# A fused two-layer cross-attention kernel: last batch rebuilt by quarters, opening work reordered

## The edit

Opening. The splits `Wh`/`Wl` move ahead of the first constants on VectorE; half of the `Vz` fill and one half of `Kz1` are filled on ScalarE at the start, the other half of `Kz1` after the first M; the first high part of G moves behind the maxima of step 1; one of the two first maxima is spread by VectorE instead of GpSimd; on PE the maxima of step 1 move behind the first scores and shift. The `scatter` copy goes (the matrix is used in f32 as loaded), and the splits `WOh`/`WOl` move ahead of the normalisation that waits for a DMA.

End. W_out of the last batch is accumulated in PSUM on top of y; the second half is done in two quarters of 256 tokens. The mask is applied to the raw outputs ahead of W_out, by GpSimd for the first half, by VectorE (out of PSUM) for the second. The reciprocal is spread in f32, without a split. `Y` is not written for the last batch. The final scaling and store are in two halves.

```diff
 # VectorE, opening
-            dve.memset(Vz[:], 0.0).then_inc(zeroed_dve, 1)
+            dve.memset(Vz[:, 0], 0.0).then_inc(zeroed_dve, 1)
+            dve.wait_ge(qk_in, 16)
+            dve.tensor_copy(Wh[:], WQKV[:, 0:2, :]).then_inc(wh_ready, 1)
+            dve.wait_ge(wh_ready, 1)
+            dve.tensor_tensor(Wl[:], WQKV[:, 0:2, :], as32(Wh[:]), ALU.subtract).then_inc(wh_ready, 1)
...
-                    high_g(at)
                     maxima(At(0), 0)
+                    dve.wait_ge(mx_taken, 2)
+                    widen(At(0), 0, 1)
                     high_g(following(at))
                     narrow_first_k(1)
...
                 maxima(at, 1)
                 if not back:
+                    high_g(START)
                     ...
                     evict_first_v(0)
-                    dve.tensor_copy(Wh[:], WQKV[:, 0:2, :]).then_inc(setup, 1)
-                    dve.wait_ge(setup, 5)
-                    dve.tensor_tensor(Wl[:], WQKV[:, 0:2, :], as32(Wh[:]), ALU.subtract).then_inc(setup, 1)
...
                 layer0(at, "PM")
+                if at.b() == 0:
+                    (WOh, WOl: the four lines below)
                 normalise(at, 0)
                 ...
                     maxima(following(at), 0)
-                if at.b() == 0:
-                    dve.wait_ge(consts_in, 16)
-                    dve.tensor_copy(scatter[:], third[:, C:5 * C].rearrange("p (n m) -> p n m", n=4)).then_inc(setup, 1)
-                    dve.wait_ge(wo_in, 16)
-                    nc.vector.tensor_copy(WOh[:], WO[:]).then_inc(wo_high, 1)
-                    dve.wait_ge(wo_high, 1)
-                    nc.vector.tensor_tensor(WOl[:], WO[:], as32(WOh[:]), ALU.subtract).then_inc(wo_rest, 1)
 # ScalarE, opening
-            nc.scalar.copy(Kz1[:], zero[:, :, None].to_broadcast([C, HR, T])).then_inc(zeroed_act, 1)
+            nc.scalar.copy(Vz[:, 1], zero[...].to_broadcast([C, NC, HP, 2, D])).then_inc(zeroed_act, 1)
+            nc.scalar.copy(Kz1[:, 0:2], zero[:, :, None].to_broadcast([C, 2, T])).then_inc(zeroed_act, 1)
...
                 layer0(at, "M")
+                if not back:
+                    nc.scalar.copy(Kz1[:, 2:4], zero[:, :, None].to_broadcast([C, 2, T])).then_inc(zeroed_act, 1)
 # TensorE, opening
                     front(at, "k1")
-                    may_max(At(0), 1)
-                    max_scores(At(0), 1)
...
                     shift(at, s)
                     if not back and s == 0:
+                        may_max(at, 1)
+                        max_scores(at, 1)
                         first_values(1)
 # GpSimd, last batch, between spread_max(at, 2) and spread_max(at, 3)
+                pool.wait_ge(last_mask_in, 16)
+                past(pool, raw_out, at, 2, 0, 1)
+                nc.gpsimd.tensor_tensor(On[:, 0], On[:, 0], last_mask[:, 0:HALF], ALU.mult).then_inc(masked_first, 1)
 # TensorE, end
-                    broadcast(before(LAST), 1, LAST)
-                    last_product(1)
+                    end = before(LAST)
+                    last_first(end)        # W_out x first half, f32, onto y0
+                    last_broadcast()       # f32 scatter x rc -> MX[0]
+                    last_y(end)            # y1 in two quarters of 256 tokens, bank of y1 and MX[1]
+                    last_second(end, 0)    # W_out x one quarter, f32, onto it
+                    last_second(end, 1)
...
-                        else:
+                        elif name != "y1" or more:
                             layer0(at, name)
-                    if is_last(at) and s + 1 == NQ:
-                        last_product(0)
                     outputs(at, s)
 # VectorE, end
-                    norm(before(LAST))
-                    recips(before(LAST), 1)
-                    last_recips()
-                    masked(LAST, last_R, 0)
-                    last_normalise()
-                    last_added(0)
-                    masked(LAST, last_R, 1)
-                    last_added(1)
+                    end = before(LAST)
+                    norm(end)
+                    last_masked(end)       # On[:, 1] = PVb * mask
+                    recips(end, 1)
+                    last_sum(take(dve, end, "y0")[:], slice(0, HALF))   # PSUM + bo * mask -> last_R
+                    last_normalise(0)      # On[:, 1] quarter *= MX[0] quarter
+                    last_normalise(1)
+                    last_bn(0, 1)
+                    last_bn(1, 1)
+                    dve.wait_ge(last_part, 1)
+                    last_sum(last_home(0), slice(HALF, HALF + QT))
+                    last_bn(2, 2)
+                    dve.wait_ge(last_part, 2)
+                    last_sum(last_home(1), slice(HALF + QT, T))
+                    last_bn(3, 3)
                     norm(LAST)
-                    scale_out(LAST)
+                    last_scale(0)
+                    last_scale(1)
```

More of the change, by code:

```diff
@@ L37 @@
 BACK = ["wo0", "wo1"]
-END = ["wo0", "rb1", "wo1"]
 OUTS = {"V0": 2, "V1": 2}
 FIRST = 3 * C + 2 * D + CH + 2 * CH + HR + 5
-THIRD = C + 4 * C + 4
+THIRD = C + 4 * C
+QT = HALF // 2
 def names_of(b):
@@ L48, in names_of @@
     if b == B:
-        return END
+        return []
     return [name for name in ORDER if not (b == 0 and name in BACK) and not (b == B - 1 and name in FRONT)
@@ L86, in program @@
         gather = third[:, 0:C].rearrange("p (n m) -> p n m", n=4)
-        lower = third[:, 5 * C:5 * C + 1]
-        scatter = sb("scatter", [C, 4, C], F32R)
+        scatter = third[:, C:5 * C].rearrange("p (n m) -> p n m", n=4)
         WO = sb("WO", [C, C])
@@ L128, in program @@
         kept = nc.dram_tensor("kept", (2 * C, 2 * CH), F32, kind="Internal").ap()
-        rch, rcs = sb("rch", [C, 2 * CH], F32R), sb("rcs", [C, 2 * CH], F32R)
         On = sb("On", [C, 2, HALF])
@@ L132, in program @@
         R = sb("R", [C, T])
-        maskb = sb("maskb", [C, T])
-        stats, last_stats = sb("stats", [C, 2, 6]), sb("last_stats", [C, 2, 6])
+        maskb, last_mask = sb("maskb", [C, T]), sb("last_mask", [C, T])
+        stats, last_stats = sb("stats", [C, 2, 6]), sb("last_stats", [C, 4, 6])
         mv = sb("mv", [C, 2])
@@ L152, in program @@
         wo_in = sem("wo_in")
-        setup = sem("setup")
+        setup, wh_ready = sem("setup"), sem("wh_ready")
         setup_pool = sem("setup_pool")
@@ L176, in program @@
         normalised = sem("normalised")
-        rden_done, rc_high, rc_split = sem("rden_done"), sem("rc_high"), sem("rc_split")
+        rden_done = sem("rden_done")
+        last_mask_in, masked_first = sem("last_mask_in"), sem("masked_first")
+        last_pv, last_raw, last_rb, last_norm = sem("last_pv"), sem("last_raw"), sem("last_rb"), sem("last_norm")
+        last_part, last_added = sem("last_part"), sem("last_added")
         wo_high, wo_rest = sem("wo_high"), sem("wo_rest")
@@ L235, in program, with last_home @@
         START, LAST = At(-1), At(B)
+        def last_home(k):
+            return misc[uses[B - 1, "y1"][0]][:, 0:QT] if k == 0 else MX[1][:, 0:QT]
         def nxt(at):
@@ L290, in split_g @@
         def split_g(eng, at, j):
-            past(eng, g_high, at, 1, 1, 1)
+            eng.wait_ge(g_high, 2 if at.b() < 0 else 1 if at.b() == 0 else at.b(2))
             n, cols = nxt(at), slice(HALF * j, HALF * j + HALF)
@@ L349, in body @@
                     store(LAST)
-                    past(sp, normed, LAST, 1, 0, 0)
-                    sp.dma_start(out[B - 1], last_R).then_inc(stored, 16)
+                    for j in range(2):
+                        past(sp, normed, LAST, 1, 0, j)
+                        cols = slice(HALF * j, HALF * j + HALF)
+                        sp.dma_start(out[B - 1][:, cols], last_R[:, cols]).then_inc(stored, 16)
                     return
@@ L369, in body @@
                     if at.b() == 0:
-                        sp.wait_ge(zeroed_act, 1)
+                        sp.wait_ge(zeroed_act, 3)
                     past(sp, cast_k, at, 2, 1, 2)
@@ L389, in body @@
                         sp.dma_start(Qz[n][h::HR, h, :], qs[h::HR, :]).then_inc(q_spread[n], 16)
-                if back:
+                if back and not is_last(at):
                     evicted(sp, at, "wo1")
                     load_mask(at.b())
+                if at.b() == 1:
+                    sp.dma_start(last_mask[:], mask[B - 1].to_broadcast([C, T])).then_inc(last_mask_in, 16)
                 if has_front(at):
@@ L396, in _ @@
             batches(body)
-            sp.wait_ge(stored, 16 * B)
+            sp.wait_ge(stored, 16 * (B + 1))
         @block.gpsimd
@@ L412, in spread_max @@
                 n = NQ * at.par + s
-                for r in range(RG):
+                for r in range(1 if at.b() == 0 and s == 0 else RG):
                     past(pool, mx_taken, at, 2 * NQ, 0, 2 * s + r + 1)
@@ L429, in split_od, with mask_first @@
```

(108 more changed lines are left out.)

## What the kernel has to compute

```python
# layer 0, per batch: y = x + g + two channel attentions (linear in x and g once their 128x128 weights are known)
x = _L0_xattn_ref(x, ctx, ...)
# layer 1: q = k = v = ctx
qh, kh, vh = proj(q, Wq, bq), proj(k, Wk, bk), proj(v, Wv, bv)      # (N, 16 chunks, 64, 8 heads, 16)
scores = jnp.einsum('bnqhd,bnkhd->bnhqk', qh, kh) * scale + mask_bias
attn = jax.nn.softmax(scores, axis=-1)
out = jnp.einsum('bnhqk,bnkhd->bnqhd', attn, vh).reshape(N, T, C)
out = (out @ W_out.T + b_out).transpose(0, 2, 1) * masks
out = out + x
mu, var = mean(out, axis=2), mean((out - mu) ** 2, axis=2)           # over the 1024 tokens
return (out - mu) * rsqrt(var + EPS)
```

## Where the time went without the edit

| | before |
|---|---|
| median of 3 runs | 447.19 us |
| profiled execution, its own time | 445.07 us |
| its span in the trace | 442.9 us |
| PE busy | 421.0 us (95%) |
| VectorE busy | 323.4 us (73%) |
| ScalarE busy | 274.0 us (62%) |
| GpSimd busy | 271.0 us (61%) |
| granted TensorE clock, mean | 0.992 |

### Its profile

How to read it: one execution, slowest core, us unless ns; L and a number is a source line. 1 busy time by engine, 2 the same in 40 slices (tenths; PEclk the granted TensorE clock), 3 DMA queues, 4 the chain that set the end, 5 groups by cost and what they waited for, 6 DMA issues and landing times.

```text
span 442.9 us, 18216 instructions
## 1 busy us (share of the span) xinstructions
PE 421.0 (95%) x7718; PEld 313.2 (71%) x7718; DVE 323.4 (73%) x586; ACT 274.0 (62%) x645; POOL 271.0 (61%) x263
## 2 busy tenths in 40 slices
PE   8899899999999999999999999999999999999981
PEld 3667668777686777767777776867777777776750
DVE  7966667777677677867867786777767677775865
ACT  8584655757475674756667475665747557575540
POOL 5834575674565766567575747657565586746670
PEclk9999999999999999999999999999999999999996
DMA  7724635437564364746555463553756554354222
GB/s 230 288 81 121 196 127 196 166 124 239 168 189 165 120 225 153 246 135 184 178 172 194 154 241 126 165 196 125 237 170 196 175 176 173 129 197 150 105 73 95
DMA packets 29480, 75.09 MB, mean 170 GB/s; under 512 B 4376, under 2 KB 8856, under 8 KB 29400
## 3 DMA queue, kind: packets, MB, share of 16 engines
q1 hardware_dynamic: 29400, 73.93, 50.1%
HBM read 51.70 MB, written 10.42 MB: 140 GB/s over the span
## 4 chain that ended last, share of the span: by engine, by line
PE 86%; DVE 7%; issue 3%; DMA 2%; POOL 1%; ACT 0%; POOLq 0%; SPq 0%; DVEq 0%
PE sc L1007 14%; PE pv L1032 8%; PE sc L1015 7%; PE dn L1046 7%; PE misc L884 7%; PE misc L921 6%; PE misc L928 6%; PE misc L894 6%; PE misc L885 5%; PE misc L886 5%; PE mx L997 3%; PE mx L993 3%; DVE Vz L717 2%; PE misc L903 2%; PE misc L900 1%
## 5 line engine op out<-in xcount | busy, mean ns | idle before, releaser
L416 POOL TENSOR_TENSOR mex<-nmx,i2b 128x512 bf16<-128x512 bf16 x128 | 134.1, 1068 | 106.1 <-DVE nmx L753 106.1
L568 ACT ACTIVATE PT<-sc,nb 128x256 f32<-128x256 f32 x256 | 108.9, 474 | 99.3 <-PE sc L1015 98.9
L753 DVE TENSOR_REDUCE nmx<-mx 128x8 bf16<-128x512 f32 x128 | 82.2, 684 | 17.6 <-PE mx L997 17.2
L1007 PE MATMUL sc<-Qz,ks 64*64 64x128 f32 x2048 | 70.6, 275 | 0.2 <-issue 0.2
L1007 PEld LDWEIGHTS sc<-Qz,ks 64*64 64x64 f32 x2048 | 55.2, 132 | 12.8 <-issue 12.8
L429 POOL TENSOR_TENSOR Odl<-On,Odh 128x512 fp32r<-128x512 f32 x30 | 40.0, 1334 | 28.6 <-DVE Odh L782 28.6
L1032 PEld LDWEIGHTS pv<-PT,Vz 128*32 128x32 f32 x2048 | 31.6, 109 | 22.4 <-ACT PT L568 12.1
L294 POOL TENSOR_TENSOR Gl<-G,Gh 128x512 fp32r<-128x512 f32 x32 | 40.1, 1273 | 5.2 <-DVE Gh L792 5.2
L1032 PE MATMUL pv<-PT,Vz 128*32 128x64 f32 x2048 | 42.2, 222 | 0.5 <-ACT PT L568 0.5
L424 POOL TENSOR_TENSOR R<-R,Y 128x512 f32<-128x512 f32 x30 | 38.2, 1276 | 5.5 <-DVE R L643 5.5
L1046 PE MATMUL dn<-PT,third 128*32 128x128 f32 x1024 | 40.5, 274 | 0.9 <-issue 0.6
(11 more groups left out here) (122 smaller groups left out, 812.9 us busy)
## 6 DMA issues: line engine op xcount, KB each, us to landing
XT<-xT_in SPq DMA_DIRECT2D x16, 512.0 KB, 5.7
GT<-gT_in SPq DMA_DIRECT2D x16, 512.0 KB, 6.7
X<-x_in SPq DMA_DIRECT2D x16, 512.0 KB, 3.5
maskb<-mask_in SPq DMA_DIRECT2D x16, 512.0 KB, 4.8
rbs<-kept SPq DMA_DIRECT2D x31, 256.0 KB
G<-g_in SPq DMA_DIRECT2D x15, 512.0 KB, 4.5
Qz<-qs SPq DMA_DIRECT2D x60, 128.0 KB, 3.1
y_out<-R SPq DMA_DIRECT2D x15, 512.0 KB, 5.6
```

The costliest lines, as they stand in the source:

```text
L416: nc.gpsimd.tensor_tensor(mex[:, n % 2, r], nmx[:, n % 2, r, :, None].to_broadcast([C, 2 * HR, CH]), i2b[:, None, :].to_broadcast([C, 2 * ...
L568: nc.scalar.activation(PT[:, n % 2, c].rearrange("p (r a) q -> p r (a q)", r=RG), SC[:, :, C * c:C * c + C], ACT.Exp, bias=nb[:, col:col + ...
L753: nc.vector.tensor_reduce(nmx[:, n % 2, r, :], MX[r][:].rearrange("p (h k) -> p h k", k=CH), AX_X, ALU.max, negate=True).then_inc(mx_taken, 1)
L1007: pe.matmul(SC[o, r, C * c:C * c + C], ks[k, par, tokens(s, c)], slots(Qz[par][k, :, tokens(s, c)], e), start=(c == 0), stop=False, skip_g ...
```

## Expected

PE was taken to set the pace almost everywhere; opening and turn 2.0 us plus end 3.5 us (3.2 and 0.3) give 5.5 us, so 447.2 - 5.5 = 441.7 us, range 439.0 to 444.3 us.

## On the chip

New time over old: 0.9879, so faster.

The changed kernel takes 440.72 us (median of 4 runs, 440.29 to 442.99); the kernel before 446.44 us (median of 4, 445.55 to 447.85). The ratio is 0.9879 with a 95% interval of 0.9834 to 0.9925: by the ratio 5.4 us less, give or take 2. The profiled execution took 440.29 us with a span of 438.4 us, against 445.07 and 442.9 us, so the pair of traces has only 4.5 us of it to show. The experiments show one place where the rest can lie.

What follows compares the result with a forecast made beforehand.

Steps and rivals of the forecast that it cites:

- PE sets the pace, and only the opening, the turn and the tail can be shortened: Whole kernel: PE sets the pace almost everywhere; gains only where PE stands still for VectorE or nothing is left to overlap.
- Opening, 0.8 us of a wait of 1.48 us: Opening: PE's first split product waits 1.48 us for VectorE's eviction behind the Wh and Wl splits; 0.8 us counted as gain.
- Turn to the second batch, 1.2 us from VectorE's queue: Second batch's start: scatter copy and W_out splits fill VectorE 3.1 us; of the product's 1.25 us wait, 1.2 us comes back.
- Opening and turn together, 2.0 us: Gain claimed for the opening (0.8 us) and the turn to the second batch (1.2 us) together: 2.0 us.
- End, 3.2 us to the last aggregate of statistics: Last batch: y1 and W_out's first half move behind the last pv, quarters shorten sum and statistics; aggregate 3.2 us earlier.
- not 2.4: Last batch: in the new order the last pv was to start some 2.4 us earlier.
- Store in halves, 0.3 us: Kernel's very end: storing the last output in halves was to gain 0.3 us.

## Review

### Why the prediction was right, and where its terms were off

Forecast was 441.7 us (439.0 to 444.3), measured 440.72 us. The direction, the range and both places were right, and so was the size: 5.5 us forecast, 5.4 us measured (3.3 to 7.4). That the two agree to 0.1 us is luck: opening, turn and store were each mis-sized, and a loss of clock in the old end, which the forecast did not have, can make up for part of it. The main cause of the outcome is the end: with the end's part alone the kernel took 441.77 us against 445.24 us, by the ratio of the runs 3.4 us less (2.1 to 4.6); with the part of the opening and the turn alone 443.12 us against the same 445.24 us, 1.9 us less (0.9 to 2.9). Together that is 5.3 us; the full change took 5.4 us off, beside other runs of the kernel before. That the parts add so closely is not shown: beside the same 445.24 us the full change with VectorE's work put back at the turn took 440.97 us and the full change with one GpSimd split held back 441.05 us, only 4.2 and 4.5 us less.

- **PE sets the pace, and only the opening, the turn and the tail can be shortened: in line with the runs.** Between the first split product of the second batch and the last batch, where the change leaves the work as it was, all traces take 363 to 368 us, with no order among the kernels.
- **Opening, 0.8 us of a wait of 1.48 us: the step that failed.** The wait went and the first split product came 0.94 us sooner, but the first step's denominators only 0.2 us. VectorE's spreading of the keys fell beside a GpSimd split and took 2.32 us in place of 1.59. With that split held back the denominators came 1.1 us sooner, but the next VectorE operations took 3.71 us in place of 1.66, and the PE products behind them (S) started at 25.97 us in place of 25.84: nothing was left of it. A gain at one wait is not a gain of the path while two engines behind it hold each other up; the forecast stopped at the wait.
- **Turn to the second batch, 1.2 us from VectorE's queue: right in mechanism, with a size that changes from run to run.** With the 3.1 us of VectorE work (a copy and the two W_out splits) put back, the first split product of the second batch starts at 44.81 in place of 44.21 us, 0.6 us; the traces of before and after differ by 1.87 us there. What separates the two is when the reciprocals return from memory. With that work in the queue the product starts 9.1 us after the normalisation that waits for them, in three traces (37.00 to 46.08, 35.76 to 44.84, 35.72 to 44.81 us); with it gone, at 44.19 to 44.35 us in four traces, whether the normalisation starts at 35.54 or at 36.18. So the move also takes up a late return, which the forecast did not have; what it is worth at 37.0 us no trace of the changed kernel shows.
- **Opening and turn together, 2.0 us:** 1.9 us in the timed runs with that part alone. The traces give 0.6 to 1.9 us, by which run of the old opening one takes.
- **End, 3.2 us to the last aggregate of statistics: right in mechanism, 2.7 us in the pair of traces.** The last weighted values (pv) came 2.0 us sooner after the first product (M) of the last batch, not 2.4: masking the first half on GpSimd (1.27 us) put that engine's next sum 0.44 us later, and the rounding of y's weights, which meets that sum in both kernels, took 0.72 us in place of 0.29, so that the first half of y started 0.43 us late. This is read from the traces, where all six with the new end have it, and was not tried by itself. From pv to the aggregate it shortened by 0.7 us. Putting the second half of y (y1) back ahead of pv alone costs 0.8 to 0.9 us of it. What the quarters, the mask and the unsplit reciprocal are worth each was not tried.
- **What the forecast did not have: the clock.** In the old end PE rests 2.0 us between the last denominators and the next product. In a trace with the old end the clock then fell to 1.2 GHz, and the last W_out product took 2.05 us in place of 1.10; in the profiled run of the kernel before it fell only behind that product. In the new end the first half's W_out, the spread of the reciprocals and y1 fill that time, and in all six traces the clock stays at 2.4 GHz through the last product. From M to the end an old end that loses the clock takes 33.5 us, one that keeps it 32.5, the new one 29.8 to 30.0 with y1 behind pv. So the end's part is worth 2.5 to 3.6 us by runs, which can be why the timed gain is above that of the pair of traces. That more than half of the runs of the kernel before pay this is an estimate from their mean clocks (15 of 25 at 0.989 or less, where the profiled run that kept the clock has 0.992).
- **Store in halves, 0.3 us: wrong.** From the aggregate to the end it takes 5.42 to 5.57 us in the five traces with halves and 5.39 us in one piece. The first half is issued 0.26 us sooner after the aggregate (1.79 against 2.05 us), but two issues follow each other (1.04 us for both), and a half lands in 2.4 us where the whole takes 3.0. A line through these two gives some 1.8 us for each store that size does not change, an estimate. The Trainium skill, "DMA: Bandwidth & Descriptors", section "Anatomy of one DMA — SWDGE (gpsimd) path", gives about 2.0 us for the fixed part on another path of issue; the traces here agree in size.

### What to carry to other kernels

When work is taken off a wait, follow the path two waits further: with VectorE and GpSimd both busy there, the time gained was spent again on operations twice as long. Work moved into a stretch in which the other engine rested got shorter here as well as hidden (2.3 us for the two W_out splits became 0.5). Work that stood behind a wait for a DMA passed a late landing on whole; moved ahead of it, it did not. At a kernel's end look for rests of PE ahead of its last products: filling them with products that had stood ahead of the rest gained part of their time here (0.9 of 1.6 us), and the clock held for what followed.

### What the runs showed of the hardware

Rounding Wh (128x256) took 2.87 us in the changed opening, from 2.90 to 5.77 us, beside GpSimd's zero fill, which ran from 2.10 to 5.62 us; the subtraction behind it took 0.42 us, where it had taken 1.14 us beside a busy GpSimd. The two W_out splits took 1.06 and 1.26 us beside GpSimd and 0.22 and 0.29 us with it at rest. Moving the weights to the front thus did not make the rounding cheap; it only used a time in which nothing waited for VectorE (its first eviction of keys starts at 6.85 us, before the change at 6.91). The Trainium skill, "SBUF — State Buffer", section "SBUF: two separate sides", says that VectorE and GpSimd share a pair of ports as an exclusive lock, held for a whole instruction: a VectorE operation in a two-port mode takes it, and whichever engine starts first blocks the other. If the rounding ran in such a mode, which the trace does not tell, the trace agrees: the rounding ended 0.15 us after the fill.
